# v from high and low parts, and the masks of two score banks by quarter-array products, in a windowed-attention layer on one core

### Which function is being tuned?

```python
def layer(x):                                  # x: (32, 512, 256) float32
    x = x + attn(layernorm(x))
    return x + ffn(layernorm(x))

def attn(x):
    q = rmsnorm(heads(x @ wq.T + bq), qn); k = rmsnorm(heads(x @ wk.T + bk), kn)
    v = heads(x @ wv.T + bv)
    allowed = (i_k <= i_q) & (i_q - i_k < 64)
    p = softmax(where(allowed, q @ k.T * 0.25, -inf))
    return (p @ v) @ wo.T + bo

def ffn(x):
    xr = mu_r * x + (1 - mu_r) * prev(x); xk = mu_k * x + (1 - mu_k) * prev(x)
    return sigmoid(xr @ W_r) * (square(relu(xk @ W_k)) @ W_v)
```

### What does the change do?

The fp32 product for v becomes six fp32r products of 256 columns for each tile (high by high, high by low, low by high, for each half of the contraction). The whole copy of the transposed input goes, and with it two ScalarE copies for each sequence. The low part is taken by VectorE instead of GpSimd, straight from the transpose's bank, one half just ahead of the last `attended`, the other between the first two `gate_kv`.

For all tiles but the first, the masks of banks n and n+1 (n even) are written together by four products of 64 rows by 64 outputs, one in each quarter of the array. The wait that frees their banks stands in the odd bank before, ahead of its last head, and from bank 3 on: it asks that the maxima of all banks up to n-2 have been taken, n being that odd bank. The wait for the loaded stacks comes behind the masks.

```diff
-        xT = sb("xT", [P, KT, L])
+        w_v_hi = sb("w_v_hi", [P, KT, D], FP32R)
+        w_v_lo = sb("w_v_lo", [P, KT, D], FP32R)
...
-                        nc.gpsimd.tensor_tensor(xT_lo[:, k, :], xT[:, k, :], xT_hi[:, k, :].bitcast(FP32), ALU.subtract)\
-                            .then_inc(xT_lo_ready, 1)
...
-                        nc.scalar.activation(xT[:, k, :], bank_t[k][:, :], ACT.Copy).then_inc(xT_ready, 1)
...
+            def low_xT(e, k):
+                dve.wait_ge(xT_hi_ready, e.after(KT, k + 1))
+                nc.vector.tensor_tensor(xT_lo[:, k, :], bank_t[k][:, :], xT_hi[:, k, :].bitcast(FP32), ALU.subtract)\
+                    .then_inc(xT_lo_ready, 1)
...
+                    if lead and n == BANKS - 1:
+                        low_xT(e, 0)
                     if attend and n % 4 == 3:
                         attended(s, t)
                 if ffn:
                     gate_kv(g, 0)
+                if lead:
+                    low_xT(e, 1)
                 if ffn:
                     gate_kv(g, 1)
...
-                token_product(bank_p[1][:, 0:D], lambda k: xT[:, k, P * t:P * t + P], w_v, True, v_done)
+                for k in range(KT):
+                    for x_half, w_half in ((xT_hi, w_v_hi), (xT_hi, w_v_lo), (xT_lo, w_v_hi)):
+                        last = nc.tensor.matmul(
+                            bank_p[1][:, 0:D], x_half[:, k, P * t:P * t + P], w_half[:, k, :],
+                            start=(k == 0 and x_half is xT_hi and w_half is w_v_hi),
+                            stop=(k == KT - 1 and x_half is xT_lo))
+                last.then_inc(v_done, 1)
+
+            def masks_a(n):
+                for half in range(2):
+                    for bank in range(2):
+                        src, rows = slice(WINDOW * bank, WINDOW * bank + WINDOW), slice(WINDOW * half, WINDOW * half + WINDOW)
+                        nc.tensor.matmul(bank_a[(n + bank) % 4][rows, :], ident_b[src, src],
+                                         mask_a[1][src, :, :].rearrange("p h k -> p (h k)"),
+                                         start=True, stop=False, skip_group_check=True,
+                                         tile_position=(WINDOW * bank, WINDOW * half))
...
-                else:
-                    pe.wait_ge(max_ready, s.after(BANKS, n - 3))
-                for half in range(2):
-                    rows = slice(WINDOW * half, WINDOW * half + WINDOW)
-                    nc.tensor.matmul(dst[rows, :], ident_b[:, rows],
-                                     mask_a[min(t, 1)][:, :, :].rearrange("p h k -> p (h k)"),
-                                     start=True, stop=False, skip_group_check=True)
+                if t == 0:
+                    ...                                   # as before, with mask_a[0]
+                elif n % 2 == 0:
+                    masks_a(n)
+                if n % (BANKS // 2) == 0:
+                    pe.wait_ge(stack_loaded[s.parity][2 * n // BANKS], s.after_half(STACK_LOADS, STACK_LOADS))
                 for j in range(4):
+                    if j == 3 and n % 2 and 3 <= n < BANKS - 1:
+                        pe.wait_ge(max_ready, s.after(BANKS, n - 1))
```

More of the change, by code:

```diff
@@ L87, in build @@
         w_k_lo = sb("w_k_lo", [P, KT, D], FP32R)
-        w_v = sb("w_v", [P, KT, D])
+        w_v_hi = sb("w_v_hi", [P, KT, D], FP32R)
+        w_v_lo = sb("w_v_lo", [P, KT, D], FP32R)
         w_o = sb("w_o", [P, KT, D])
@@ L149, in build @@
         xk = gate[:, :, :].rearrange("p (k a) d -> p k (a d)", k=KT)
-        w_qk, w_k = xT, xr[:, :, 0:D]
+        w_qk, w_k, w_v = x2T[:, :, 0:L], xr[:, :, 0:D], xr[:, :, D:2 * D]
         st1 = sb("st1", [P, TILES, 6])
@@ L185, in build @@
             "bo_ready", "mixed", "kvr_ready", "o_turned", "o_inverse", "o_normed", "oT_ready", "x1_ready")
-        xT_ready, sq_ready, v_ready, part0_ready, part1_ready, neg0_ready, neg1_ready = sems(
-            "xT_ready", "sq_ready", "v_ready", "part0_ready", "part1_ready", "neg0_ready", "neg1_ready")
+        sq_ready, v_ready, part0_ready, part1_ready, neg0_ready, neg1_ready = sems(
+            "sq_ready", "v_ready", "part0_ready", "part1_ready", "neg0_ready", "neg1_ready")
         x2T_ready, halves_ready, relu_ready, kact_ready, gate_ready, prob_ready = sems(
@@ L417, in body @@
                         normalise(e, t + 1)
-                if lead:
-                    for k in range(KT):
-                        pool.wait_ge(xT_hi_ready, e.after(KT, k + 1))
-                        nc.gpsimd.tensor_tensor(xT_lo[:, k, :], xT[:, k, :], xT_hi[:, k, :].bitcast(FP32), ALU.subtract)\
-                            .then_inc(xT_lo_ready, 1)
                 if attend:
@@ L598, in body @@
                             if past(count := e.after(TILES, 0)):
+                                act.wait_ge(qk_done, count)
                                 act.wait_ge(v_done, count)
-                        nc.scalar.activation(xT[:, k, :], bank_t[k][:, :], ACT.Copy).then_inc(xT_ready, 1)
-                        if k == 0:
-                            if past(count := e.after(TILES, 0)):
-                                act.wait_ge(qk_done, count)
                         nc.scalar.activation(xT_hi[:, k, :], bank_t[k][:, :], ACT.Copy).then_inc(xT_hi_ready, 1)
@@ L637, in _ @@
                 const(nc.vector.memset(v_mix[i][0:WINDOW, 0, :, :], 0.0))
-            for w, w_hi, w_lo in ((w_qk, w_qk_hi, w_qk_lo), (w_k, w_k_hi, w_k_lo)):
+            for w, w_hi, w_lo in ((w_qk, w_qk_hi, w_qk_lo), (w_k, w_k_hi, w_k_lo), (w_v, w_v_hi, w_v_lo)):
                 const(nc.vector.tensor_copy(w_hi[:, :, :], w[:, :, :]))
@@ L961, in scores_a @@
                         pe.wait_ge(kvr_ready, count)
-                else:
-                    pe.wait_ge(max_ready, s.after(BANKS, n - 3))
-                for half in range(2):
-                    rows = slice(WINDOW * half, WINDOW * half + WINDOW)
-                    nc.tensor.matmul(dst[rows, :], ident_b[:, rows],
-                                     mask_a[min(t, 1)][:, :, :].rearrange("p h k -> p (h k)"),
-                                     start=True, stop=False, skip_group_check=True)
+                if t == 0:
+                    for half in range(2):
+                        rows = slice(WINDOW * half, WINDOW * half + WINDOW)
+                        nc.tensor.matmul(dst[rows, :], ident_b[:, rows],
+                                         mask_a[0][:, :, :].rearrange("p h k -> p (h k)"),
+                                         start=True, stop=False, skip_group_check=True)
+                elif n % 2 == 0:
+                    masks_a(n)
+                if n % (BANKS // 2) == 0:
+                    pe.wait_ge(stack_loaded[s.parity][2 * n // BANKS], s.after_half(STACK_LOADS, STACK_LOADS))
                 for j in range(4):
+                    if j == 3 and n % 2 and 3 <= n < BANKS - 1:
+                        pe.wait_ge(max_ready, s.after(BANKS, n - 1))
                     for half in range(2):
@@ L1067, in body @@
                     if attend:
-                        if n % (BANKS // 2) == 0:
-                            pe.wait_ge(stack_loaded[s.parity][2 * n // BANKS], s.after_half(STACK_LOADS, STACK_LOADS))
                         scores_a(s, n)
@@ L1074, in body @@
                         if front:
-                            pe.wait_ge(xT_hi_ready, f.after(KT, KT))
+                            pe.wait_ge(xT_lo_ready, f.after(KT, KT))
                         else:
```

### What did one profiled run look like?

One profiled execution on the slowest core, in us unless ns is written; L12 is line 12 of the kernel. 1 busy time (PEld: TensorE's weight loads), 2 busy tenths in 40 slices (PEclk: granted clock), 3 DMA queues, 4 the chain that ended last, 5 costly groups with the idle time before them and its releaser, 6 DMA issues.

```text
span 1749.5 us, 59028 instructions
## 1 busy us (share of the span) xinstructions
PE 1660.7 (95%) x22405; PEld 1220.1 (70%) x22405; DVE 1278.2 (73%) x2969; ACT 1172.1 (67%) x2209; POOL 885.0 (51%) x828
## 2 busy tenths in 40 slices
PE   1589999999999999999999999999999999999985
PEld 1457777777777777777777777777777777777664
DVE  3677777777777777777777778777777787777752
ACT  0457766667767666777666687766677776667743
POOL 5234546455555545555555555555555546455333
PEclk9799999999999999999999999999999999999997
DMA  2322234333223433323443323344332334433220
GB/s 66 95 74 70 80 102 110 104 94 91 81 80 107 110 99 99 86 78 84 111 110 99 99 74 85 90 111 111 96 90 79 87 96 110 111 87 95 63 67 25
DMA packets 265072, 157.70 MB, mean 90 GB/s; under 512 B 16034, under 2 KB 264611, under 8 KB 264868
## 3 DMA queue, kind: packets, MB, share of 16 engines
q1 hardware_dynamic: 264868, 154.47, 32.8%
HBM read 35.40 MB, written 16.78 MB: 30 GB/s over the span
## 4 chain that ended last, share of the span: by engine, by line
PE 93%; POOL 2%; DVE 2%; issue 1%; ACT 1%; DMA 0%; SPq 0%; POOLq 0%; DVEq 0%; ACTq 0%
PE bank_p L914 20%; PE bank_p L930 10%; PE bank_o L1016 10%; PE bank_s L990 9%; PE bank_s L996 7%; PE bank_o L914 7%; PE bank_t L1039 5%; PE bank_s L966 4%; PE bank_o L974 4%; PE bank_t L907 4%; PE bank_t L1032 4%; PE bank_s L974 3%; PE bank_o L966 3%; PE bank_p L903 2%; PE bank_s L1093 1%
## 5 line engine op out<-in xcount | busy, mean ns | idle before, releaser
L584 ACT ACTIVATE prob<-bank_s 128x512 f32<-128x512 f32 x512 | 305.1, 596 | 123.0 <-PE bank_s L996 119.8
L996 PEld LDWEIGHTS bank_s<-q_st,k_st 99*128 99x128 bf16 (+1 forms) x4096 | 188.5, 100 | 80.6 <-issue 27.7
L996 PE MATMUL bank_s<-q_st,k_st 99*128 99x64 bf16 (+1 forms) x4096 | 207.2, 194 | 0.0
L379 POOL TENSOR_TENSOR parts<-rest,parts 128x512 bf16<-128x512 f32 x128 | 150.6, 1177 | 105.1 <-ACT parts L524 105.1
L990 PE MATMUL bank_s<-mask_b,ident_b 128*128 128x512 bf16 x512 | 199.6, 390 | 4.3 <-DMA q_st<-neg_p 4.3
L453 ACT ACTIVATE v_own<-bank_p 128x256 f32<-128x256 f32 x128 | 48.4, 378 | 217.9 <-PE bank_p L914 217.1
L692 DVE TENSOR_REDUCE smax<-bank_s 128x4 f32<-128x512 f32 x256 | 166.3, 681 | 20.2 <-PE bank_s L974 20.2
L692 DVE TENSOR_REDUCE smax<-bank_o 128x4 f32<-128x512 f32 x256 | 166.3, 681 | 18.4 <-PE bank_o L974 18.4
L464 ACT ACTIVATE sq<-qk 128x512 f32<-128x512 f32 x128 | 152.1, 1188 | 7.9 <-DVE qk L671 6.4
L409 POOL TENSOR_SCALAR rstd<-mv 128x4 f32<-128x4 f32 x32 | 7.4, 230 | 294.9 <-DVE mv L658 294.9
L369 POOL TENSOR_SCALAR x_in<-x_in,mv,rstd 128x256 f32<-128x256 f32 x128 | 155.9, 1225 | 0.2 <-POOL rstd L411 0.2
(11 more groups left out here) (132 smaller groups left out, 4452.6 us busy)
## 6 DMA issues: line engine op xcount, KB each, us to landing
q_st<-parts SPq DMA_DIRECT2D x384, 128.0 KB, 2.5
k_st<-parts SPq DMA_DIRECT2D x384, 128.0 KB, 2.5
x_in<-x SPq DMA_DIRECT2D x32, 512.0 KB, 3.9
x<-x SPq DMA_DIRECT2D x32, 512.0 KB, 3.5
out<-x SPq DMA_DIRECT2D x32, 512.0 KB, 2.9
q_st<-neg_p SPq DMA_DIRECT2D x96, 16.0 KB, 2.1
xT<-wqkT SPq DMA_DIRECT2D x1, 512.0 KB
w_v<-wvT SPq DMA_DIRECT2D x1, 256.0 KB
```

The lines of the kernel that those rows point to most:

```text
L379: nc.gpsimd.tensor_tensor(parts[:, 2, :, P * t:P * t + P], rest[t % 2][:, :, :], parts[:, 1, :, P * t:P * t + P], ALU.subtract).then_inc(p ...
L584: nc.scalar.activation(prob[n % 3][:, :, :].rearrange("p h q -> p (h q)"), bank_s[n % 2][:, :], ACT.Exp).then_inc(prob_ready, 1)
L996: last = nc.tensor.matmul(dst[P - (hi - lo):P, WINDOW * j:WINDOW * j + WINDOW], k[0:ROWS, h, lo:hi], q[0:ROWS, h, WINDOW * i:hi], start=Fa ...
```

### How long did it take before?

| | |
|---|---|
| time, median of 3 runs | 1752.47 us (1749.26 to 1753.24) |
| profiled execution, its own time | 1751.31 us |
| its span in the trace | 1749.5 us |
| TensorE busy / mean granted clock | 1660.7 us (95%) / 0.984 |
| VectorE, ScalarE, GpSimd busy | 1278.2 (73%), 1172.1 (67%), 885.0 us (51%) |
| chain that ended last | 93% TensorE, 2% GpSimd, 2% VectorE |
| v product (line 914), fp32, 256 columns | x512, 394 ns each |
| q and k product of a high and a low part (line 930), fp32r, 512 columns | x256, 399 ns each |
| masks of the first scores (line 966) | x1024, 211.5 us |
| row maxima on VectorE (line 692) | x512, 681 ns each |
| low part on GpSimd (line 422) | x64, 1269 ns each |

### What happened to the run time?

New time over old: 1.0319, so slower.

The changed kernel takes 1808.14 us (median of 4 runs, 1806.39 to 1810.01) against 1751.78 us for the kernel before in the same comparison: a ratio of 1.0319, 95% interval 1.0304 to 1.0334. It is slower by 56.4 us, about 1.8 us for each of the 32 sequences.

The account below looks back on a forecast made before the run. TensorE was taken to bound the kernel (93% of the chain). A step: 0.9 us stall, less 0.4 for v, less 0.1 for masks, 0.4 us; times about 32 steps, 13 us: 1765 us, between 1737 and 1795, 0.60 slower.

Parts of the forecast that it names:

- The stall at bank 3: Before bank 3's last head TensorE waits for the maxima of banks 0 and 1; transposes shift by about 0.9 us.
- The waits at banks 7 and 13: No term in the forecast sum; only the faster case let waits for maxima swallow half of the masks' 1.3 us a step.
- Quarters that return almost nothing: One pair of masks for two saves 0.22 us, two array-shape switches cost about 0.1 us each; 0.1 us a step.
- v: Six fp32r passes in place of eight save 0.1 to 0.2 us a product; 0.4 us a step for three products.
- VectorE's subtractions: Two new subtractions for each sequence on VectorE push the start of its maxima later rather than sooner; no size given.
- The top of the loop: No term in the forecast: it counted no waits or late instructions ahead of a step's first bias product.

Follow-up runs that it names:

- With full-height masks in the same places: Changed kernel with bank 3's wait moved to the last transpose, 188 instructions put ahead, and two banks' masks as four full-height products of half the outputs: 1771.65 us.
- with quarters: Changed kernel with bank 3's wait moved to the last transpose behind it and 188 instructions put ahead, masks still in quarters: 1765.72 us, ratio 1.0082.

### Why was the prediction wrong?

The direction was right; the size was not. It gave 1765 us, 1737 to 1795, and the kernel took 1808.14 us.

The main cause is the new place and depth of the waits for the row maxima that come with masks for two banks at once. The masks part alone made the kernel 50.3 us slower (1802.72 against 1752.47 us); v from high and low parts alone left it within measurement (1755.04 us, ratio 0.9986 to 1.005).

- **The stall at bank 3: right.** The prediction read off two timelines that VectorE ends its second maximum 0.9 us after TensorE has issued bank 3. With the masks part alone the transposes behind bank 3 came 1.01 us later than before. Moving this one wait to the last of the transposes shortened a step by 0.96 us (52.50 to 51.54) and brought the changed kernel from 1808 to 1777 us. The prediction also said that the first v product's gain is lost in this stall, and it is: the transposes start 5.49 us into a step with the new v and 5.48 with the old.
- **The waits at banks 7 and 13: not in the sum. This is the step that failed.** The prediction counted nothing for them. At each, TensorE needs 0.95 us from the first head of bank 6 (or 12) to the v product, where two banks' scores and the switch to v would take 0.54 us: 0.41 us, twice a step, an estimated 26 us in 32 steps. The wait asks for the maximum of the bank that was scored right behind a q and k product, and VectorE first clips that product: product done, clip 0.6, maximum 0.7 us, then the last head and only then v. Before, nothing ahead of that v product asked for a later maximum than that of bank 3 (or 9); now it is that of bank 5 (or 11). In every one of 22 steps of the changed kernel the last head starts 0.05 to 0.06 us after that maximum ends. Against the old order about half of the 0.41 us shows as loss: the masks of one bank, some 0.2 us, were taken out of these stretches, and the way from the q and k product to v still grew by 0.20 and 0.17 us. The other half is what the early masks would have returned there. No run took these two waits away alone, so their price is read from the starts. The idle time that the profile puts against them (5.9 us for each place) understates it: at bank 7 it shows 0.19 us, but the last head starts 0.76 us after the fourteen products ahead of it began, which at 0.22 us for eight take 0.39.
- **Quarters that return almost nothing: right.** The prediction set a saved pair of masks, 0.22 us, against two switches of about 0.1 us, and counted 0.1 us a step. Four quarters do run side by side, but the scores follow 0.34 us after them, and they start 0.34 us after the scores ahead, 0.22 us without a switch. With full-height masks in the same places the kernel took 1771.65 us, with quarters 1765.72 us: 5.9 us, 0.18 us a step, or 0.03 us for each of 192 pairs. The quarters of the pairs 6 and 7, 12 and 13 cannot return anything anyway, since their stretch ends with the wait.
- **v: right for one product, a little oversized in the sum.** It takes 0.90 us instead of 1.07 from its start to the next masks; 0.1 to 0.2 us had been estimated. With the old masks a step got 0.44 us shorter by it, but in the changed kernel only 0.32 us (52.82 with the masks part alone, 52.50 with both), where 0.4 us had been counted.
- **VectorE's subtractions: nearly free, but not where they were feared.** They were to delay the maxima, and do not (5.48 and 5.49 us above). They cost at the end of a step: the last residual sum, which VectorE took 1.16 us after the start of its product as soon as that was done, comes 1.31 us after it when the second subtraction has pushed back the work ahead of it, and the step's last stretch is some 0.1 us longer. That is part of why v returns less than its products save.
- **The top of the loop: not in the sum.** TensorE stood 22.2 us ahead of the first bias product of a step, in waits of up to 3.8 us. With 188 instructions put ahead of its program, and nothing else changed, that wait fell to 0.6 us, the fetched pieces from 204 to 191, and the time by 13.9 us. The change puts 32 more products into TensorE's loop, and v alone shows the same wait (16.2 us, 202 pieces), the masks part alone does not (0.8 us, 190 pieces).

The sum for a step, in the prediction's terms: the stall 1.01 us, where 0.9 had been counted; the masks and their other waits 0.53 us longer (1.54 in all with the masks part alone, 51.28 to 52.82), where 0.1 us shorter had been counted; v 0.32 us shorter, where 0.4 had been counted. That is 1.22 us instead of 0.4, which is what a step without waits at its top grew by (51.28 to 52.50). Without the two waits at banks 7 and 13, an estimated 0.82 us, a step would have grown by the 0.4 us that were forecast; that it comes out so well is partly luck, since the errors of the other terms, 0.1 to 0.2 us each, then cancel. In 32 steps 1.22 us make 39 us; with the 13.9 us of late instructions 53 of the 56.4 us. The rest, some 3 us, lies ahead of the loop, which the changed kernel enters at 188.1 us instead of 182.5, 5.6 us later, where two steps of scores explain 2.4; its cause stays open.

That the range was too narrow on the slow side follows: it allowed for one of the three places in a step at which the new waits cost time, and for no late instructions.

### What carries over to other kernels?

A wait that is moved ahead in a queue holds up everything behind it, also what does not need it: lay the waited-for engine's timeline beside it at every place where it occurs, not only at the first, and look there at which job that engine does in between. Fewer instructions in a group save little where entering and leaving the group's array shape costs as much as one of them; read the switch from start to start in the trace. And after a change, compare the fetched instruction pieces and the waits without a releaser at the top of the loop: a small growth of the program can cost more than the work it removes (here 13.9 us against the 10 us that v gave back in 32 steps).

### What did the runs show of the hardware?

- Products of fp32r with 256 columns start 0.12 us apart, half of the 0.23 us with 512 columns.
- Four products in the four quarters of TensorE, two of them into the same partitions of different banks, run side by side: 0.34 us for the group with the switch out of it, while four of full height and half the outputs take 0.44 us.
- Instructions can be late at a loop's top: seven waits of 2.4 to 3.8 us in 14 turns, and none in the loop when 188 instructions ahead of it shifted its place. (The Trainium skill, Runtime: NRT & Kernel Launch, Instruction fetch mechanics, says that instructions come in blocks of 16 KiB and that a taken branch breaks the sequential prefetch; the trace agrees on the size, 3.34 MB in 204 pieces, and on a wait behind the back edge of up to 3.8 us. The section calls the crossing of a block mostly hidden; here, with one more piece in each turn of the loop, it was not in half of the turns.)
- After such a wait TensorE can run at half its clock. Windows of the changed kernel (stretch, us, busy us of TensorE, granted clock, DMA share, GB/s):

```profile
500.00:505.80 5.80, 5.80 (x43) 1.00 0.73 179
505.80:509.60 3.80, 0.03 (x1) 1.00 0.47 134
510.70:514.10 3.40, 3.40 (x22) 0.50 0.21 67
514.10:520.00 5.90, 5.82 (x74) 1.00 0.41 127
```

It stood still for 3.8 us, and about a microsecond after it began again the granted clock was 0.50 (1.2 GHz) for 3.4 us, then 1.00 (2.4 GHz) again. Of the seven late turns four show this, and their first step took 53.1 to 53.3 us; behind the other three the clock stayed at 1.00, and the step took 51.8 to 52.0.
